# Rounding and rescaling the first quantised activations on ScalarE instead of VectorE

## The chip, the cores and the metric

The kernel runs on one core of a Trainium2 chip. A core has five engines that work in parallel and wait for each other by semaphores: TensorE (PE in the profile: matrix products and transposes, with PEld for loading its weights), VectorE (DVE), ScalarE (ACT), GpSimd (POOL) and SyncE (SP, which here only issues transfers). The metric is the time of one execution in device microseconds (us), the median of three runs.

## What is computed

There are 64 sequences of 64 tokens with 256 channels, so 4096 tokens. Two residual blocks follow each other. The part that matters here is the beginning of the first block:

```python
def act_quant(x):
    scale = 127.0 / jnp.clip(jnp.max(jnp.abs(x), axis=-1, keepdims=True), 1e-05)
    return jnp.clip(jnp.round(x * scale), -128, 127) / scale

def bit_linear(x, w):            # act_quant(x) times the weight rounded to -1, 0, 1 and a scale
    ...
y = jnp.clip(einsum(x * styles, weight) * dcoefs + bias, -256, 256)
h = bit_linear(y, w1)            # 256 -> 1024
h = silu(depthwise_conv1d(h, conv_w, conv_b))
x = x + bit_linear(h, w2)        # 1024 -> 256
```

The second block has a low-rank product per sequence, a product with a ternary weight, GELU, a layer norm over 1024 channels, a ternary product back to 256 channels, and the residual sum.

## The kernel before

The 4096 tokens are cut into eight groups of 512. A group is four tiles of 128 tokens, so y, the clipped and modulated input, is a tile of 128 partitions x 4 x 256 numbers. The program is a hand-written software pipeline of steps s = -1 to 9. In step s four groups are at work: group a = s + 1 is modulated and quantised, group b = s goes through the first product, the convolution, SiLU and the second quantisation, group d = s - 1 through the second product, the low-rank product and GELU, and group e = s - 2 through the last product and the norm. Each engine has its own function `step`, in which its calls stand in a fixed order, and it runs them strictly in that order. Steps 2 to 5 are a hardware loop, the others are written out. Step -1 has only a, step 0 has a and b, step 1 has a, b and d, steps 2 to 6 have all four, and later steps have no a.

The path of y within a step is this. DVE multiplies two products into y (`demodulate`, L779), clips it to +-256 (`clip`, L786), and takes the largest absolute value per token (L789). `quantise` works out the factor y_stat[3] = 127 / max (L796 to L800), its inverse (L802) and y_back (L808). Then come eight passes of 128x256: four multiply a tile by y_stat[3] and add 12582912 (`ROUND`), which rounds in float32 (L804), four subtract it and multiply by y_back (L813). Each of the last four raises `xq_ready`. TensorE waits for all four and transposes y into two banks, gbank0 and gbank1 (`transpose_xq`, L1174); the second bank also has to be free of z, so it waits for `z_split` of group d. ScalarE copies each bank rounded to xq_hi (`high_xq`, L592), and DVE subtracts to get the rest, xq_lo (`low_part`, L821). Both go into the first product of the next step (`hidden`, L1195).

Around it, ScalarE's order in a step is: taps and SiLU of b, `take_x1t` (two copies, L544), `load_table(Gelu)` (L596: a dummy call of GELU on one column, so that the table of GELU is loaded ahead of its use), `take_z` (two copies to z_tok, L560), `high_z` (z_parts, L551), `high_xq`, four GELUs (L529), `take_scale` (L571), four GELUs, `cast_hidden` (four casts, L582), `load_table(Silu)`. In step -1 three calls on weights stand ahead of `high_xq` (`round_weight`, L481, and two `weight_sum`, L474), in step 0 the 30 decoder copies of `take_unit` (L490).

DVE's order behind `quantise` is: `ln_tile` of e, the first half of `hidden_max` (L846, the largest value of b's hidden activations, 2.3 us per half), `split_z` (L899, waits for z_parts), `finish_tile` of e (L937), `low_part` 0, the second half of `hidden_max`, `ln_tile`, `hidden_scale` (starts with L854), `low_part` 1, and then the rounding of the hidden activations (L875, which waits for `take_scale`).

TensorE's order there is: `transpose_x1` (L1251), the low-rank product (L1264), `spread_z` (L1280, waits for z_tok), `transpose_xq`, four products ahead of GELU (`fc`, L1300), products of e (`project`, L1311), `transpose_max` (L1209, waits for both halves of `hidden_max` and for `low_part` 0), more of `project`, `spread_scale` (L1218, waits for `hidden_scale`), and then the last four `fc` with `project` between them. In step 0 the sums of the projection weight (L1098) stand between L1174 and L1209.

Of the kernel before, what the change touches and what calls it, by code (L numbers as in the profile page):

```python
# [22 lines left out]
P = 128  # L23
# [4 lines left out]
def adaln_ffn_program(  # L28
# [42 lines left out]
    with ExitStack() as ctx:  # L71
        def sb(name, shape, dt=F32):
            return ctx.enter_context(nc.sbuf_tensor(name, shape, dt))
# [44 lines left out]
        y = sb("y", [P, TT, C])  # L118
        y_stat = sb("y_stat", [P, 5, TT])
        y_back = sb("y_back", [P, TT])  # L120
        xq_hi = sb("xq_hi", [P, CK, GT], F32R)
        xq_lo = sb("xq_lo", [P, CK, GT], F32R)
        cv = sb("cv", [P, 4, GT])
# [337 lines left out]
        def _(act):  # L461
# [76 lines left out]
            def take_x1t(g):  # L538

                n = num(g)  # L540
                for k in range(CK):
                    act.wait_ge(x1t_psum, 2 * n + k + 1)
                    wait_past(act, z_psum, n)
                    nc.scalar.activation(x1_t[:, k, :], gbank[k][:, :], ACT.Copy).then_inc(x1t_ready, 1)  # L544
# [8 lines left out]
            def take_z(g):  # L553

                n = num(g)
                act.wait_ge(zt_psum, n + 1)
                wait_past(act, z_psum, n)
                for h in range(2):
                    rows = slice(h * SEQ, (h + 1) * SEQ)
                    nc.scalar.activation(  # L560
                        z_tok[rows, :, :, :],
                        gbank[0][rows, 0:TT * 2 * KP].rearrange("p (t b r) -> p t b r", t=TT, b=2)[:, :, h, :]
                        .unsqueeze(2).broadcast_to([SEQ, TT, P // KP, KP]),
                        ACT.Copy).then_inc(z_taken, 1)
# [8 lines left out]
            def cast_hidden(g):  # L573
# [6 lines left out]
                for t in range(TT):  # L580
# [2 lines left out]
                                         hq_int[:, t * P:(t + 1) * P, :].rearrange("p t c -> p c t"), ACT.Copy)\  # L583
                      .then_inc(hq_ready, 1)

            def high_xq(g):

                n = num(g)
                for k in range(CK):
                    act.wait_ge(xqt_psum, 2 * n + k + 1)  # L590
                    wait_past(act, h_psum, HC * n)
                    nc.scalar.activation(xq_hi[:, k, :], gbank[k][:, :], ACT.Copy).then_inc(xq_hi_ready, 1)  # L592

            def load_table(function):

                nc.scalar.activation(unused[:, :], minus_half[:, :], function)  # L596

            def step(j, s):
                _, a, b, d, e = stages(j, s)
                setup = s if isinstance(j, int) else None  # L600
                if setup == 0:
                    round_weight(1, "w2")
                for c in range(HC):
                    if b is not None:
                        centre_tap(num(b), c)
                    if setup == 0 and c == 2:
                        weight_sum(3, "proj")
                    if c in (2, 4) and a is not None:
                        take_demod(a, c // 2 - 1)
                    if b is not None and c >= 2:  # L610
                        silu(num(b), c - 2)
                    if e is not None and (b is not None or d is not None):
                        square_chunk(e, c)
                if b is not None:
                    silu(num(b), HC - 2)
                    silu(num(b), HC - 1)
                if setup == 0:
                    for unit in range(4, UNITS):
                        take_unit(unit)
                if setup == -1:  # L620
                    round_weight(0, "w1")
                    weight_sum(1, "w2")
                    weight_sum(2, "fc")
                if d is not None:
                    take_x1t(d)
                    load_table(ACT.Gelu)
                    take_z(d)
                    high_z(d)
                if a is not None:
                    high_xq(a)  # L630
                if d is not None:
                    for c in range(HC // 2):
                        gelu_chunk(d, c)
                        if b is None:
                            square_chunk(d, c)
                if b is not None:
                    take_scale(b)
                if d is not None:
                    for c in range(HC // 2, HC):
                        gelu_chunk(d, c)  # L640
                        if b is None:
                            square_chunk(d, c)
                if b is not None:
                    cast_hidden(b)
                    load_table(ACT.Silu)
# [6 lines left out]
        def _(dve):  # L652
# [129 lines left out]
            def clip(g):  # L782

                n = num(g)
                dve.wait_ge(y_scaled, 2 * n + 2)
                nc.vector.tensor_scalar(y[:, :, :], y[:, :, :], 256.0, -256.0, ALU.min, ALU.max)\  # L786
                  .then_inc(y_clipped, 1)
                dve.wait_ge(y_clipped, n + 1)
                nc.vector.tensor_reduce(y_stat[:, 0, :], y[:, :, :], AX_X, ALU.max,  # L789
                                        apply_absolute_value=True).then_inc(y_maxed, 1)  # L790

            def quantise(g):

                n = num(g)
                dve.wait_ge(y_maxed, n + 1)
                nc.vector.tensor_scalar(y_stat[:, 1, :], y_stat[:, 0, :], 1e-5, None, ALU.max).then_inc(y_scale, 1)  # L796
                dve.wait_ge(y_scale, 5 * n + 1)
                nc.vector.reciprocal(y_stat[:, 2, :], y_stat[:, 1, :]).then_inc(y_scale, 1)
                dve.wait_ge(y_scale, 5 * n + 2)
                nc.vector.tensor_scalar(y_stat[:, 3, :], y_stat[:, 2, :], 127.0, None, ALU.mult).then_inc(y_scale, 1)  # L800
                dve.wait_ge(y_scale, 5 * n + 3)
                nc.vector.reciprocal(y_stat[:, 4, :], y_stat[:, 3, :]).then_inc(y_scale, 1)  # L802
                for t in range(TT):
                    nc.vector.tensor_scalar(y[:, t, :], y[:, t, :], y_stat[:, 3, t:t + 1], ROUND, ALU.mult,  # L804
                                            ALU.add).then_inc(y_rounded, 1)
                    if t == 0:
                        dve.wait_ge(y_scale, 5 * n + 4)
                        nc.vector.tensor_scalar(y_back[:, :], y_stat[:, 4, :], wstat[:, 0, 3:4], None, ALU.mult)\  # L808
                          .then_inc(y_scale, 1)
                dve.wait_ge(y_scale, 5 * n + 5)  # L810
                for t in range(TT):
                    dve.wait_ge(y_rounded, TT * n + t + 1)
                    nc.vector.tensor_scalar(y[:, t, :], y[:, t, :], -ROUND, y_back[:, t:t + 1], ALU.add,  # L813
                                            ALU.mult).then_inc(xq_ready, 1)

            def low_part(g, k):

# [638 lines left out]
```

## Time and profile before

| | |
|---|---|
| median of three runs | 437.69 us (437.5 to 440.33) |
| profiled execution: own time | 440.97 us |
| profiled execution: span from first to last instruction | 439.2 us |
| mean granted clock of TensorE | 0.928 of full speed |
| TensorE busy (PE) | 369.3 us, 84% of the span |
| DVE busy | 317.4 us, 72% |
| ScalarE busy | 298.5 us, 68% |
| GpSimd busy | 142.4 us, 32% |

The profile is of one execution. Busy time is a sum over the whole span, and no engine is busy throughout; which engine is waited for has to be read from the timeline of a step. The sums of the prediction are made against the profiled execution, whose own time lies 3.28 us above the median.

### The profile page before, as it was taken

The numbers are of one execution on the slowest core, as the hardware profiler recorded it, in microseconds if no ns is written. First come the engines' busy times: TensorE is split into PE (matmuls) and PEld (weight loads), VectorE is DVE, ScalarE is ACT, GpSimd is POOL, SyncE is SP. The second block draws the span as 40 slices with busy tenths as digits, with TensorE's granted clock in tenths as the row PEclk, the third lists the DMA queues.
The fourth block names the chain that finished last, engine by engine and source line by source line (L and its number), as shares of the span: only waits on it lengthen the run. The fifth ranks groups of instructions, "written<-read, shape, count | busy, mean of one in ns | idle before, by whom it ended". The sixth has DMA issues, their size and how long they took to land. (4 is left out here: it accounts for less than half of the span.)

```text
span 439.2 us, 6287 instructions
## 1 busy us (share of the span) xinstructions
PE 369.3 (84%) x1914; PEld 304.3 (69%) x1914; DVE 317.4 (72%) x611; ACT 298.5 (68%) x442; POOL 142.4 (32%) x157
## 2 busy tenths in 40 slices
PE   2729978986679988898989898989898969888996
PEld 1518777755457877687768686868687757677785
DVE  2585798859866996698678867886789768764442
ACT  1278782955399748984898489848984799475610
POOL 2123750071006510660157115801460146040011
PEclk9977998996588999899989998999899989997999
DMA  7980029000000003000200011001000100010011
GB/s 234 444 335 3 1 66 341 24 1 0 1 0 3 1 0 93 5 0 1 85 11 0 0 57 39 0 0 48 1 1 1 48 0 3 0 49 1 0 49 48
DMA packets 13416, 21.92 MB, mean 50 GB/s; under 512 B 1744, under 2 KB 10576, under 8 KB 12752
## 3 DMA queue, kind: packets, MB, share of 16 engines
q1 hardware_dynamic: 12816, 21.42, 13.7%
q10 hardware_dynamic: 576, 0.20, 0.4%
q8 instruction: 12, 0.20, 0.2%
q14 instruction: 12, 0.10, 0.1%
HBM read 17.42 MB, written 4.19 MB: 49 GB/s over the span
## 5 line engine op out<-in xcount | busy, mean ns | idle before, releaser
L1311 PE MATMUL pbank<-wst,gelu 128*128 128x258 f32 x512 | 129.4, 387 | 0.4
L1311 PEld LDWEIGHTS pbank<-wst,gelu 128*128 128x128 f32 x512 | 93.6, 191 | 12.7 <-issue 0.5
L829 DVE SCALAR_TENSOR_TENSOR cv<-hbank,convw_s,cv 128x504 f32<-128x504 f32 x64 | 47.4, 742 | 56.0 <-ACT cv L504 55.6
L511 ACT ACTIVATE hid<-cv 128x512 f32<-128x512 f32 x64 | 75.3, 1176 | 3.8 <-DVE cv L837 3.7
L408 POOL TENSOR_TENSOR rstd<-ln_stat,minus_half 128x1 f32<-128x1 f32 x32 | 22.3, 697 | 134.8 <-DVE ln_stat L928 134.8
L1195 PE MATMUL hbank<-xq_hi,w1q 128*128 128x512 f32 x128 | 45.8, 440 | 17.4 <-DVE cv L837 15.9
L504 ACT ACTIVATE cv<-hbank,convb_s,convw_s 128x512 f32<-128x512 f32 x64 | 49.2, 773 | 13.9 <-PE hbank L1195 13.5
L422 POOL TENSOR_TENSOR square_sum<-square_sum,square 128x512 f32<-128x512 f32 x36 | 46.0, 1279 | 31.7 <-ACT square L536 31.3
L837 DVE SCALAR_TENSOR_TENSOR cv<-hbank,convw_s,cv 128x504 f32<-128x504 f32 x64 | 47.0, 734 | 0.0
L529 ACT ACTIVATE gelu<-hbank 128x512 f32<-128x512 f32 x64 | 35.4, 601 | 12.6 <-PE hbank L1300 12.6
L536 ACT ACTIVATE square<-gelu 128x512 f32<-128x512 f32 x64 | 40.9, 646 | 3.9 <-DVE square_sum L909 3.5
L1195 PE MATMUL hbank<-xq_lo,w1q 128*128 128x512 f32 x128 | 43.1, 420 | 0.0
L875 DVE TENSOR_TENSOR cv<-hid,cv 128x1024 int8<-128x1024 f32 x32 | 37.6, 1221 | 1.6 <-ACT cv L571 1.3
L1195 PEld LDWEIGHTS hbank<-xq_hi,w1q 128*128 128x128 f32 x128 | 22.1, 200 | 23.6 <-DVE cv L837 18.9
L846 DVE TENSOR_REDUCE cv<-hid 128x256 f32<-128x2048 f32 x16 | 36.4, 2277 | 0.0
L1156 PE MATMUL gbank<-modw_s,xm 128*128 128x256 f32 x112 | 34.4, 440 | 1.2 <-DVE y L779 1.0
L582 ACT ACTIVATE hq<-cv 128x1024 bf16<-128x1024 int8 x32 | 33.7, 1132 | 1.4 <-DVE cv L875 1.4
L1241 PE MATMUL gbank<-w2q,hq 128*128 128x256 bf16 x256 | 30.9, 275 | 1.2 <-ACT hq L582 1.2
L366 POOL TENSOR_TENSOR xm<-xt_in,style 128x512 f32<-128x512 f32 x16 | 16.3, 1040 | 45.2 <-PE gbank L1158 27.3
L1195 PEld LDWEIGHTS hbank<-xq_lo,w1q 128*128 128x128 f32 x128 | 25.7, 201 | 6.3
L1241 PEld LDWEIGHTS gbank<-w2q,hq 128*128 128x128 bf16 x256 | 24.0, 99 | 8.0 <-issue 4.0
L1300 PE MATMUL hbank<-z_parts,g_parts 128*128 128x512 f32 x64 | 27.7, 505 | 1.1 <-DVE z_parts L899 1.1
(149 smaller groups left out, 600.8 us busy)
## 6 DMA issues: line engine op xcount, KB each, us to landing
xt_in<-in_x_t SPq DMA_DIRECT2D x8, 512.0 KB, 8.0
xs<-in_x SPq DMA_DIRECT2D x8, 512.0 KB, 8.1
xs<-in_dec_w SPq DMA_DIRECT2D x1, 3840.0 KB, 17.9
out<-xs SPq DMA_DIRECT2D x7, 512.0 KB, 3.2
hid<-in_w_t SPq DMA_DIRECT2D x2, 1024.0 KB, 10.8
gelu<-in_fc_t SPq DMA_DIRECT2D x1, 1024.0 KB, 11.3
gelu<-in_proj_t SPq DMA_DIRECT2D x1, 1024.0 KB, 19.3
modw_s<-in_mod_w SPq DMA_DIRECT2D x1, 256.0 KB, 3.0
```

The costliest lines, as they stand in the source:

```text
L422: nc.gpsimd.tensor_tensor(total, total, square[:, c % 4, :], ALU.add)\
L504: nc.scalar.activation(cv[:, c % 4, :], hbank[c % 4][:, :], ACT.Identity, bias=convb_s[:, c:c + 1], scale=convw_s[:, c, 1:2]).then_inc(tap ...
L511: nc.scalar.activation(hid[:, :, c], cv[:, c % 4, :], ACT.Silu).then_inc(silu_done, 1)
L529: nc.scalar.activation(gelu[:, p, c, :], hbank[c % 4][:, :], ACT.Gelu).then_inc(gelu_done, 1)
L536: nc.scalar.activation(square[:, c % 4, :], gelu[:, p, c, :], ACT.Square).then_inc(square_done, 1)
L829: nc.vector.scalar_tensor_tensor(out=o[:, :, 1:SEQ], in0=h[:, :, 0:SEQ - 1], scalar=convw_s[:, c, 0:1], in1=o[:, :, 1:SEQ], op0=ALU.mult, ...
L837: nc.vector.scalar_tensor_tensor(out=o[:, :, 0:SEQ - 1], in0=h[:, :, 1:SEQ], scalar=convw_s[:, c, 2:3], in1=o[:, :, 0:SEQ - 1], op0=ALU.mu ...
L846: nc.vector.tensor_reduce(hid_max[:, half], hid[:, half, :], AX_X, ALU.max, apply_absolute_value=True).then_inc(hid_maxed, 1)
L875: nc.vector.tensor_tensor(hq_int[:, at, :], hid[:, at, :], scale_b[:, at].unsqueeze(2).broadcast_to([P, P, HC]), ALU.mult)\
L1195: mm = nc.tensor.matmul(hbank[c % 4][:, :], w1q[:, k, c * P:(c + 1) * P], q[:, k, :], start=(m == 0), stop=(m == len(parts) - 1))
L1241: mm = nc.tensor.matmul(gbank[u][:, h * C:(h + 1) * C], hq[:, c, t * P:(t + 1) * P], w2q[:, c, :], start=(c == 0), stop=(c == HC - 1))
L1311: nc.tensor.matmul(pj[:, 0:C + 2], gelu[:, p, c, t * P:(t + 1) * P], wst[:, c, :], start=(c == 0), stop=(c == HC - 1))
```

## The change

The rounding of y is moved from DVE to ScalarE. DVE's `quantise` stops after the factors, y_stat[3] and y_back. ScalarE copies each tile of y times y_stat[3] into a new tile y_int of int8 (`round_y`, where the conversion rounds), and then copies y_int times y_back back into y (`scale_y`), raising `xq_ready`. Four copies each, of 128x256. `round_y` is called for the first two tiles between `take_x1t` and `take_z`, for the other two between `take_z` and `high_z`; `scale_y` stands behind `high_z`. `load_table(Gelu)` moves from ahead of `take_z` to behind `scale_y`, ahead of `high_xq`.

```diff
+        y_int = sb("y_int", [P, TT, C], INT8)
...
+            def round_y(g, tiles):
+
+                n = num(g)
+                act.wait_ge(y_scale, 5 * n + 3)
+                wait_past(act, xq_ready, TT * n)
+                for t in tiles:
+                    nc.scalar.activation(y_int[:, t, :], y[:, t, :], ACT.Copy, scale=y_stat[:, 3, t:t + 1])\
+                      .then_inc(y_rounded, 1)
+
+            def scale_y(g):
+
+                n = num(g)
+                act.wait_ge(y_scale, 5 * n + 5)
+                for t in range(TT):
+                    act.wait_ge(y_rounded, TT * n + t + 1)
+                    nc.scalar.activation(y[:, t, :], y_int[:, t, :], ACT.Copy, scale=y_back[:, t:t + 1])\
+                      .then_inc(xq_ready, 1)
...
                 if d is not None:
                     take_x1t(d)
+                if a is not None:
+                    round_y(a, range(0, 2))
+                if d is not None:
+                    take_z(d)
+                if a is not None:
+                    round_y(a, range(2, TT))
+                if d is not None:
+                    high_z(d)
+                if a is not None:
+                    scale_y(a)
+                if d is not None:
                     load_table(ACT.Gelu)
-                    take_z(d)
-                    high_z(d)
                 if a is not None:
                     high_xq(a)
...
                 dve.wait_ge(y_scaled, 2 * n + 2)
+                wait_past(dve, xq_ready, TT * n)
                 nc.vector.tensor_scalar(y[:, :, :], y[:, :, :], 256.0, -256.0, ALU.min, ALU.max)\
...
-                for t in range(TT):
-                    nc.vector.tensor_scalar(y[:, t, :], y[:, t, :], y_stat[:, 3, t:t + 1], ROUND, ALU.mult,
-                                            ALU.add).then_inc(y_rounded, 1)
-                    if t == 0:
-                        dve.wait_ge(y_scale, 5 * n + 4)
-                        nc.vector.tensor_scalar(y_back[:, :], y_stat[:, 4, :], wstat[:, 0, 3:4], None, ALU.mult)\
-                          .then_inc(y_scale, 1)
-                dve.wait_ge(y_scale, 5 * n + 5)
-                for t in range(TT):
-                    dve.wait_ge(y_rounded, TT * n + t + 1)
-                    nc.vector.tensor_scalar(y[:, t, :], y[:, t, :], -ROUND, y_back[:, t:t + 1], ALU.add,
-                                            ALU.mult).then_inc(xq_ready, 1)
+                dve.wait_ge(y_scale, 5 * n + 4)
+                nc.vector.tensor_scalar(y_back[:, :], y_stat[:, 4, :], wstat[:, 0, 3:4], None, ALU.mult)\
+                  .then_inc(y_scale, 1)
```

What ScalarE has in a row in step 1 before, from the copies of x_t to the GELUs (the same order as in the loop's steps, which differ in the index arithmetic between the calls):

```order
L544 ACTIVATE x_t<-gbank 128x512 [waits x1t_psum] x2
L596 ACT_TABLE_LOAD
L596 ACTIVATE unused<-minus_half 128x1
L560 ACTIVATE z_tok<-gbank 64x512 [waits zt_psum]
L560 ACTIVATE z_tok<-gbank 64x512
L551 ACTIVATE z_parts<-gbank 128x512 [waits z_psum]
L592 ACTIVATE xq_hi<-gbank 128x512 [waits h_psum,xqt_psum] x2
L529 ACTIVATE gelu<-hbank 128x512 [waits f_psum] x4
```

The same stretch of step 1 with the change (line numbers are those of the new program: L593 is `round_y`, L602 `scale_y`, L615 `load_table`):

```order
L545 ACTIVATE x_t<-gbank 128x512 [waits x1t_psum] x2
L593 ACTIVATE y_int<-y,y_stat 128x256 [waits xq_ready,y_scale]
L593 ACTIVATE y_int<-y,y_stat 128x256
L561 ACTIVATE z_tok<-gbank 64x512 [waits zt_psum]
L561 ACTIVATE z_tok<-gbank 64x512
L593 ACTIVATE y_int<-y,y_stat 128x256 [waits xq_ready,y_scale]
L593 ACTIVATE y_int<-y,y_stat 128x256
L552 ACTIVATE z_parts<-gbank 128x512 [waits z_psum]
L602 ACTIVATE y<-y_int,y_back 128x256 [waits y_rounded,y_scale]
L602 ACTIVATE y<-y_int,y_back 128x256 [waits y_rounded] x3
L615 ACT_TABLE_LOAD
L615 ACTIVATE unused<-minus_half 128x1
```

The two roundings stand on either side of z_tok, the scaled copies behind z_parts, and the table load with its dummy call has moved from ahead of z_tok to the place between the scaled copies and xq_hi.

ScalarE in step -1 before, at the weights (wsum and hq are the sums and the rounded copies of the weights):

```order
L481 ACTIVATE hq<-hid,wstat 128x2048 [waits wscale_step]
L474 ACTIVATE hq,wsum<-hid 128x2048 [waits ld_w2]
L474 ACTIVATE hq,wsum<-gelu 128x2048 [waits ld_fc,wsum_ready]
L592 ACTIVATE xq_hi<-gbank 128x512 [waits xqt_psum,wsum_ready]
L592 ACTIVATE xq_hi<-gbank 128x512 [waits xqt_psum]
```

The same place with the change:

```order
L475 ACTIVATE hq,wsum<-gelu 128x2048 [waits ld_fc,wsum_ready]
L593 ACTIVATE y_int<-y,y_stat 128x256 [waits y_scale,wsum_ready]
L593 ACTIVATE y_int<-y,y_stat 128x256
L593 ACTIVATE y_int<-y,y_stat 128x256 [waits y_scale]
L593 ACTIVATE y_int<-y,y_stat 128x256
L602 ACTIVATE y<-y_int,y_back 128x256 [waits y_rounded,y_scale]
L602 ACTIVATE y<-y_int,y_back 128x256 [waits y_rounded] x3
L611 ACTIVATE xq_hi<-gbank 128x512 [waits xqt_psum] x2
```

All eight copies stand in a row between the last weight sum and xq_hi. In step 0 they stand in the same way between the 30 decoder copies and xq_hi.

## Rows read from the trace of the kernel before

**Rows 1.** Timeline, ScalarE, step 2: start, length (us), engine, line, operation [idle before <-releaser].
```profile
148.42 1.10 ACT L544 ACTIVATE x_t<-gbank 128x512 f32<-128x512 f32 x2
149.54 1.28 ACT L596 ACT_TABLE_LOAD   x1
150.84 0.20 ACT L596 ACTIVATE unused<-minus_half 128x1 f32<-128x1 f32 x1
151.70 1.21 ACT L560 ACTIVATE z_tok<-gbank 64x512 f32<-64x512 f32 x2 [0.66 <-PE gbank L1264]
154.23 0.60 ACT L551 ACTIVATE z_parts<-gbank 128x512 fp32r<-128x512 f32 x1 [1.33 <-PE gbank L1280]
155.54 0.60 ACT L592 ACTIVATE xq_hi<-gbank 128x512 fp32r<-128x512 f32 x1 [0.71 <-PE gbank L1174]
...
163.18 0.60 ACT L571 ACTIVATE cv<-gbank 128x512 f32<-128x512 f32 x1 [3.27 <-PE gbank L1218]
```
**Rows 2.** Timeline, DVE, step 2.
```profile
150.25 0.44 DVE L800 TENSOR_SCALAR y_stat<-y_stat 128x4 f32<-128x4 f32 x1
...
155.85 0.69 DVE L899 TENSOR_TENSOR z_parts<-gbank,z_parts 64x512 fp32r<-64x512 f32 x1
...
156.98 0.68 DVE L821 TENSOR_TENSOR xq_lo<-gbank,xq_hi 128x512 fp32r<-128x512 f32 x1
157.57 2.28 DVE L846 TENSOR_REDUCE cv<-hid 128x256 f32<-128x2048 f32 x1
```
**Rows 3.** Timeline, TensorE, step 2.
```profile
154.82 0.60 PE L1174 MATMUL gbank<-ident,y 128*128 128x128 f32 x4
156.69 0.63 PE L1174 MATMUL gbank<-ident,y 128*128 128x128 f32 x4 [1.27 <-DVE z_parts L899]
...
160.49 0.60 PE L1209 MATMUL gbank<-ident,cv 128*128 128x128 f32 x4
```
**Rows 4.** Groups of DVE: line, operation, count | busy us, mean ns | idle before.
```profile
L804 DVE TENSOR_SCALAR y<-y,y_stat 128x256 f32<-128x256 f32 x32 | 9.6, 344 | 0.0
...
L813 DVE TENSOR_SCALAR y<-y,y_back 128x256 f32<-128x256 f32 x32 | 9.1, 351 | 0.0
```
**Rows 5.** Groups of ScalarE: calls with and without a scale operand.
```profile
L481 ACT ACTIVATE hq<-hid,wstat 128x2048 int8<-128x2048 f32 x2 | 4.0, 2002 | 1.2 <-DVE wstat L712 1.2
L474 ACT ACTIVATE hq<-hid 128x2048 bf16<-128x2048 f32 x2 | 3.8, 1909 | 1.9 <-DMA hid<-in_w_t 1.9
...
L468 ACT ACTIVATE demod_b<-demod_b 128x256 f32<-128x256 f32 x1 | 0.4, 416 | 5.9 <-DVE demod_b L673 5.9
```
**Rows 6.** Timeline, ScalarE and DVE, step 1.
```profile
110.28 0.60 ACT L551 ACTIVATE z_parts<-gbank 128x512 fp32r<-128x512 f32 x1 [2.17 <-PE gbank L1280]
...
113.66 0.69 DVE L821 TENSOR_TENSOR xq_lo<-gbank,xq_hi 128x512 fp32r<-128x512 f32 x1
```
**Rows 7.** Timeline, all engines, step -1.
```profile
28.43 0.19 ACT L474 ACTIVATION_READ_ACCUMULATOR hq<-gelu 128x1 f32 x1
...
29.46 1.97 PE L1174 MATMUL gbank<-ident,y 128*128 128x128 f32 x8 [2.44 <-DVE y L813]
...
32.84 1.22 PE L1195 MATMUL hbank<-xq_hi,w1q 128*128 128x512 f32 x2 [1.41 <-DVE xq_lo L821]
```
**Rows 8.** Timeline, ScalarE, TensorE and DVE, step 0.
```profile
59.22 6.27 ACT L490 ACTIVATE u_all<-hbank,decb_s 128x64 f32<-128x64 f32 x30
...
65.42 1.97 PE L1174 MATMUL gbank<-ident,y 128*128 128x128 f32 x8 [2.91 <-DVE y L813]
...
71.97 0.69 DVE L854 TENSOR_REDUCE h_stat<-gbank 128x4 f32<-128x512 f32 x1 [1.62 <-PE gbank L1209]
```
**Rows 9.** Windows: stretch, length, busy of PE, PEld, DVE, ACT, POOL; clock; DMA.
```profile
156.00:158.00 2.00, 1.31 (x8) 1.21 (x9) 1.97 (x4) 0.78 (x3) 0.00 (x0) 1.00 0.00 0
174.00:176.00 2.00, 0.54 (x3) 0.11 (x1) 1.55 (x3) 2.00 (x4) 0.18 (x1) 1.00 0.82 261
...
178.00:180.00 2.00, 1.56 (x4) 1.18 (x4) 1.44 (x3) 2.00 (x4) 1.27 (x1) 0.50 0.01 4
```

## The prediction

> **What bounds the kernel now.** In the table of busy time TensorE leads, yet the chain of waits runs through four engines in turn, so I read the timeline of one middle step (s = 2, from 146 us; steps 2 to 6 repeat it to within 0.2 us), one engine after the other.
>
> ScalarE first [rows 1]. It copies x_t until 149.52, loads the GELU table (1.28) and makes a dummy call (0.20) while it would wait anyway for the low-rank product, copies z_tok at 151.70 and z_parts at 154.23 to 154.83, and xq_hi at 155.54. After its four GELUs it stands 3.27 us until TensorE has spread the hidden scale (L1218 to L571). So late in the step it is that scale which everybody waits for.
>
> The scale's way back: L1218 needs DVE's scale chain, that needs the transposed maxima (L1209), and those need DVE's second `hidden_max`. DVE [rows 2] does `split_z` at 155.85, `low_part` 0 at 156.98 and the second `hidden_max` at 157.57, which ends at 159.85. TensorE [rows 3] starts L1209 at 160.49, 0.64 us after that end, since its own queue brings it there no sooner: ahead of it stand the second y transposes, which waited 1.27 us for `split_z` and started at 156.69. So two paths nearly tie: DVE (159.85 and a handover) and TensorE (160.49). DVE has 0.59 us to spare if 0.05 is left for the handover.
>
> **What is taken away.** Per group DVE loses eight passes, 0.34 to 0.35 us each [rows 4]. They overlap slightly, so DVE comes some 2.0 us sooner to what stands behind. The new waits on earlier work (`clip` for the scaled copies of the group before) were met a step earlier and cost nothing.
>
> **What is added: price of one copy.** No 128x256 Copy with a scale operand stands in the trace. From [rows 5]: at 2048 columns the call with a scale operand (L481) takes 2.00, one without (L474) 1.91, so the operand costs 0.10. A call of 256 columns without operand (L468) takes 0.42, which makes 0.51 with it; a straight line from 2048 columns (1.91) to 512 columns (0.60, z_parts in [rows 1]) gives 0.38 at 256, and 0.48 with it. I take 0.49. The next call starts 0.10 before the end of the last (two x_t copies in 1.10, one of that shape takes 0.60), so copies follow each other at 0.39: four take 3 x 0.39 + 0.49 = 1.66, eight 3.22. The bounds are the nearest rows on both sides: a call of 256 columns without operand (0.42, step 0.32) gives 1.38 and 2.66; a call of 512 columns (0.60, step 0.50) gives 2.10 and 4.10. The value lies nearer the lower one, as the width does.
>
> **What is moved.** The table load no longer stands in ScalarE's idle time after x_t, but behind the four scaled copies and ahead of `high_xq`; the new program has the load there (its rows stand with the change), and [rows 1] show that ScalarE has no wait left to hide it in.
>
> **Step by step.**
>
> Middle steps (2 to 6). The factor y_stat[3] is ready at 150.69 [rows 2]; the first two roundings run from 150.8 to 151.7 in the gap ahead of z_tok, which needs TensorE until 151.70 anyway. The other two fit into the 1.3 us between z_tok and z_parts. These four are free: the cover is the wait for the low-rank product, and 0.1 us of it is left. The scaled copies are not covered: z_parts ends at 154.83, the copies run from 154.73 to 156.39, the table load to 157.69, the dummy to 157.91, xq_hi 0 from 157.81 to 158.41 (before: 156.14). On DVE `low_part` 0 stands ahead of the second `hidden_max`. DVE is there at 156.0 (`split_z` at 154.86, then the 1.13 to `low_part` as before), 1.0 sooner than before, and then waits to 158.44. The second `hidden_max` ends at 158.44 + 0.59 + 2.28 = 161.31, which is 1.46 later than before. Of that 0.59 is the slack found above: L1209 starts at 161.36 and not 160.49, **0.87 us later**. TensorE's own path does not overtake it: transposes at 156.44 and 156.93, and the 3.80 from the second of them to L1209 as before gives 160.73. Behind L1209 everything is in the order of before and waited for (scale chain, L1218, the last GELUs, the casts, the next step's taps), so the 0.87 goes into the period. Five such steps: 4.35.
>
> Step 1 [rows 6] has neither project products nor `finish_tile` in the way, and I give its DVE path no slack: z_parts ends at 110.88, copies to 112.44, load and dummy to 113.96, xq_hi 0 to 114.46; `low_part` 0 starts at 114.48 and not 113.66: **0.82**.
>
> Step -1 has no z, hence no gap to hide in. ScalarE [rows 7] is in its weight sums until 28.62, and the eight copies are queued behind them. Eight copies: 31.84, and the transposes start at 31.89 and not 29.46: **2.43**. They are waited for (TensorE stood 2.44 for y, then 1.41 for xq_lo before its first hidden matmul).
>
> Step 0 likewise [rows 8]: the 30 decoder copies hold ScalarE until 65.49; eight copies end at 68.61, transposes at 68.66 and not 65.42: **3.24**. TensorE waited 2.91 for y there, DVE then 1.62 for what stands behind the transposes. No wait in these rows names a transfer, so nothing else fills this time.
>
> Sum: 2.43 + 3.24 + 0.82 + 4.35 = 10.84 us. The span goes from 439.2 to 450.0, the profiled execution's own time from 440.97 to 451.8. That execution was 3.3 us above the median, so for the median I predict 437.69 + 10.84 = **448.5 us**. With the lower price of a copy the setup steps take 1.12 less and each of the six others 0.28 less (8.0 in all, 445.7); with the upper one 1.76 and 0.44 more (15.2, 452.9). That is the forecast's own range.
>
> One rule of the Trainium skill would make the moved load dearer: "ScalarE: Activation LUTs", section "What ACT_TABLE_LOAD costs", puts a drain of about 1.38 us on top of a load. The load in [rows 1] starts 0.02 after the copies ahead of it and the dummy 0.02 behind it, so this trace does not show one; with it the sum would be six times 1.38 longer (456.8).
>
> **The rivals.**
>
> Faster: DVE is the bound, and the 2.0 us that it gains reach the end. For it speaks that DVE is busy almost without a break from `clip` to the second `hidden_max`. `split_z` would come 0.95 sooner (z_parts allows it from 154.86), the transposes and L1209 with it: 0.95 x 5, and in step 1 up to the whole 2.0; if setup waits hid the other copies too, 437.7 - 6.7 = 431.0. It decides at one point: xq_hi 0 has to end by 157.5 in a middle step, 0.9 before my figure. Against it is the order itself, in which `low_part` 0 waits for ScalarE. The Trainium skill speaks for this one ("Perfetto Trace Analysis", "Optimizing Scalar/DVE Operations": with DVE saturated, moving work to Scalar may make sense). DVE is not saturated here by its busy share, so the trace bears the rule out little. Chance 0.03.
>
> No change: half of the lateness in the middle steps is absorbed, and the setup steps hide theirs behind something that I take for waiting on them; 437.7 + 5 x 0.4 = 440. The waits in [rows 7, 8] name y itself and what is made of it. Chance 0.07.
>
> Slower still: the clock. TensorE's idle stretch ahead of the y transposes grows from 1.27 to about 1.6 us (154.82 to 156.44), and a second one of 0.6 opens ahead of L1209. In [rows 9] the granted clock stayed at full speed (1.00, 2.4 GHz) with the first gap of before, but fell to half (0.50, 1.2 GHz) in 178 to 180 after 0.54 us of work in 174 to 176. If half of the 4.3 us from the transposes to L1209 (156.44 to 160.73) ran at half speed, TensorE would come to L1209 at 162.9 and not 161.36, 1.5 more per middle step: 456.0. Chance 0.14. The drain above gets 0.01.
>
> **How the numbers follow.** The forecast has 0.75. Its own range with a little on each side, down toward no change and up to a clock that falls in one step or so, is 444.5 to 453.0, and leaves out about 2 in 10. About 1% is what a measurement of this kernel can tell from no change: slower by more than that (over 442.1) 0.90, same 0.07, faster 0.03.
>
> **What would show it.** Right: the y_int and y copies near 0.49; in each middle step the load about 1.6 us behind z_parts; DVE waiting some 2.4 us for xq_hi ahead of `low_part` 0; L1209 late by 0.9, directly behind `hidden_max`; first transposes near 31.9, and near 71 in step 0 (68.7 and the shift of 2.4). DVE's busy time falls by some 18 us, ScalarE's grows by about 26. Wrong: L1209 still 0.6 behind `hidden_max`, a clock of 0.50 between the y transposes and L1209, setup transposes that start late with nobody waiting, or copies outside 0.42 to 0.60.

## The result and the profile after

| | before | after |
|---|---|---|
| median | 438.12 us (437.5 to 440.33, 4 runs) | 448.03 us (445.36 to 451.4, 4 runs) |
| ratio, 95% interval | | 1.0228 (1.0188 to 1.0269) |
| profiled execution, own time and span | 440.97, 439.2 | 446.58, 444.8 |
| mean granted clock | 0.928 | 0.931 |

The change makes the kernel 2.3% slower. Busy time of the profiled execution after, from the page:

```profile
PE 366.1 (82%) x1914; PEld 300.3 (68%) x1914; DVE 301.7 (68%) x547; ACT 323.2 (73%) x506; POOL 143.2 (32%) x157
```

DVE lost 15.7 us, ScalarE gained 24.7. The new copies, from the view of the tile y (count, shortest, median and longest duration in ns, first and last start):

```profile
L593 ACT ACTIVATE y_int<-y,y_stat x32: 492/507/757, 25.4 to 337.6; 128x256 int8<-128x256 f32 x32
L602 ACT ACTIVATE y<-y_int,y_back x32: 492/495/743, 27.0 to 340.1; 128x256 f32<-128x256 int8 x32
```

Step 2, ScalarE, answering to [rows 1] (the step begins 3.77 us later here):

```profile
152.19 1.11 ACT L545 ACTIVATE x_t<-gbank 128x512 f32<-128x512 f32 x2
154.59 0.91 ACT L593 ACTIVATE y_int<-y,y_stat 128x256 int8<-128x256 f32 x2 [1.29 <-DVE y_stat L829]
155.47 1.21 ACT L561 ACTIVATE z_tok<-gbank 64x512 f32<-64x512 f32 x2
156.71 0.91 ACT L593 ACTIVATE y_int<-y,y_stat 128x256 int8<-128x256 f32 x2
158.01 0.60 ACT L552 ACTIVATE z_parts<-gbank 128x512 fp32r<-128x512 f32 x1 [0.39 <-PE gbank L1300]
158.50 1.69 ACT L602 ACTIVATE y<-y_int,y_back 128x256 f32<-128x256 int8 x4
160.21 1.28 ACT L615 ACT_TABLE_LOAD   x1
161.50 0.20 ACT L615 ACTIVATE unused<-minus_half 128x1 f32<-128x1 f32 x1
161.61 1.06 ACT L611 ACTIVATE xq_hi<-gbank 128x512 fp32r<-128x512 f32 x2
...
168.00 0.60 ACT L572 ACTIVATE cv<-gbank 128x512 f32<-128x512 f32 x1 [3.38 <-PE gbank L1238]
```

The roundings lie on both sides of z_tok and the waits for z_tok and z_parts have shrunk from 0.66 and 1.33 us to nothing and 0.39. From 158.01 to 162.67 ScalarE has no gap: z_parts, scaled copies, load, dummy, xq_hi. DVE and TensorE in the same step, answering to [rows 2] and [rows 3]:

```profile
158.64 0.69 DVE L919 TENSOR_TENSOR z_parts<-gbank,z_parts 64x512 fp32r<-64x512 f32 x1 [0.99 <-ACT z_parts L552]
...
162.32 0.69 DVE L841 TENSOR_TENSOR xq_lo<-gbank,xq_hi 128x512 fp32r<-128x512 f32 x1 [2.47 <-ACT xq_hi L611]
162.93 2.27 DVE L866 TENSOR_REDUCE cv<-hid 128x256 f32<-128x2048 f32 x1
```
```profile
160.24 1.09 PE L1194 MATMUL gbank<-ident,y 128*128 128x128 f32 x8 [1.48 <-ACT y L602]
...
165.26 0.66 PE L1229 MATMUL gbank<-ident,cv 128*128 128x128 f32 x4 [0.58 <-DVE cv L866]
```

DVE gained its 2 us and now waits longer than that: 0.99 for z_parts, then 2.47 for xq_hi. L1229 (the old L1209) used to come late because TensorE's own queue reached it last; now it waits for the second `hidden_max`. The setup steps -1 and 0, ScalarE and TensorE, answering to [rows 7] and [rows 8]:

```profile
25.16 0.19 ACT L475 ACTIVATION_READ_ACCUMULATOR hq<-gelu 128x1 f32 x1
25.38 1.70 ACT L593 ACTIVATE y_int<-y,y_stat 128x256 int8<-128x256 f32 x4
26.98 1.69 ACT L602 ACTIVATE y<-y_int,y_back 128x256 f32<-128x256 int8 x4
...
58.15 6.27 ACT L491 ACTIVATE u_all<-hbank,decb_s 128x64 f32<-128x64 f32 x30
64.01 1.94 ACT L593 ACTIVATE y_int<-y,y_stat 128x256 int8<-128x256 f32 x4
65.60 1.93 ACT L602 ACTIVATE y<-y_int,y_back 128x256 f32<-128x256 int8 x4
```
```profile
28.73 1.97 PE L1194 MATMUL gbank<-ident,y 128*128 128x128 f32 x8 [4.78 <-ACT y L602]
...
67.58 1.97 PE L1194 MATMUL gbank<-ident,y 128*128 128x128 f32 x8 [6.16 <-ACT y L602]
```

TensorE's wait for y has grown from 2.44 to 4.78 and from 2.91 to 6.16. The first `clip` of this execution began at 20.64 and that of before at 23.91, so times in step -1 compare after adding 3.27.

That earlier start is also why the two profiled spans differ by 5.6 us only. Measured from each start of `clip` to the next, the intervals after are longer by 2.20 and 3.13 (setup), 1.71, 1.33, 0.68, 0.26 and 0.14, and the rest behind the last `clip` is shorter by 0.58: 8.87, less the 3.27. The shrinking series is not the change. From `clip` to L1209 or L1229 each middle step is 0.78 to 1.00 longer (table below); from there to the next `clip` steps 4 and 5 are 0.73 and 0.75 us *shorter* than before, though the change moves no work in that stretch. What differs there is the clock: behind the L1209 of step 4 before, it falls to 0.50 (columns as in [rows 9]), and in the changed kernel it stays at 1.00 throughout these two steps.

```profile
266.00:268.00 2.00, 1.97 (x7) 1.41 (x7) 1.72 (x3) 2.00 (x4) 0.57 (x2) 0.64 0.00 0
268.00:270.00 2.00, 2.00 (x6) 1.64 (x7) 1.39 (x2) 2.00 (x4) 1.14 (x2) 0.51 0.00 0
```

The last experiments take this up.

Starts of `clip` to starts of L1209 (L1229), and from there to the next `clip`, in us, worked out from the timelines; steps 2 to 6 (2 to 5 in the last row) as means. The columns behind "after" are runs that are described below:

| | before | after | load late | no passes | hybrid | before, filled | after, filled |
|---|---|---|---|---|---|---|---|
| step 0, to L1209 | 12.49 | 15.62 | 16.02 | 10.05 | 13.78 | 12.48 | 16.10 |
| step 1 | 15.62 | 16.46 | 16.29 | 13.92 | 15.79 | 15.61 | 16.48 |
| steps 2 to 6 | 13.15 | 14.07 | 13.48 | 12.12 | 12.26 | 13.17 | 14.07 |
| steps 2 to 5, L1209 to next clip | 31.36 | 31.02 | 31.11 | 32.00 | 31.36 | 30.51 | 30.55 |

### The profile page after: what moved, and what is told of

Read it like the earlier page. It is cut to its first block and busy times, and to the rows that moved or that the text cites. A ratio compares the mean times of both kernels' runs of the same rounds, so it can differ in the third digit from the quotient of the medians.

```text
span 444.8 us, 6306 instructions
## 1 busy us (share of the span) xinstructions
PE 366.1 (82%) x1914; PEld 300.3 (68%) x1914; DVE 301.7 (68%) x547; ACT 323.2 (73%) x506; POOL 143.2 (32%) x157
## 5 line engine op out<-in xcount | busy, mean ns | idle before, releaser
L1215 PE MATMUL hbank<-xq_hi,w1q 128*128 128x512 f32 x128 | 46.7, 448 | 17.5 <-DVE cv L857 16.1
L1176 PE MATMUL gbank<-modw_s,xm 128*128 128x256 f32 x112 | 32.6, 423 | 2.3 <-DVE y L807 2.2
L1261 PE MATMUL gbank<-w2q,hq 128*128 128x256 bf16 x256 | 31.8, 280 | 1.3 <-ACT hq L583 1.2
```

The source lines that it names most:

```text
L1215: mm = nc.tensor.matmul(hbank[c % 4][:, :], w1q[:, k, c * P:(c + 1) * P], q[:, k, :], start=(m == 0), stop=(m == len(parts) - 1))
L1261: mm = nc.tensor.matmul(gbank[u][:, h * C:(h + 1) * C], hq[:, c, t * P:(t + 1) * P], w2q[:, c, :], start=(c == 0), stop=(c == HC - 1))
```

## The experiments

The kernel before was timed anew beside each group of runs: 438.73 us (21 runs) beside the first four, 438.47 (11) beside the next four and 438.99 (23) beside the last three.

**Setup back on DVE.** Steps -1 and 0 (groups 0 and 1) keep the passes, all else is as changed.

```diff
             def round_y(g, tiles):
                 n = num(g)
+                if isinstance(n, int) and n < 2:
+                    return
...
             def scale_y(g):
                 n = num(g)
+                if isinstance(n, int) and n < 2:
+                    return
...
+                if isinstance(n, int) and n < 2:
+                    for t in range(TT):
+                        nc.vector.tensor_scalar(y[:, t, :], y[:, t, :], y_stat[:, 3, t:t + 1], ROUND, ALU.mult,
+                                                ALU.add).then_inc(y_rounded, 1)
...
+                    return
```

> In steps -1 and 0 (the first two groups) DVE keeps its eight passes and ScalarE makes no copies; steps 1 to 6 are as in the changed kernel. If the setup steps cost 2.4 and 3.2 us because nothing covers the eight copies there, this is 5.7 us faster than the changed kernel: about 442.3 (ratio to the kernel before 1.010), and the y transposes of step 0 start about 35.9 us after those of step -1, as before, instead of 38.9. If the copies in the setup steps were hidden and all of the loss lies in the middle steps, it stays at 448.

Measured 444.08 us (442.66 to 445.36), ratio 1.0136 (1.0105 to 1.0167). By the times the setup steps are some 4.0 of the 9.9, less than the 5.7 expected. In the profiled execution of this run, whose step 0 has the passes of before, that step still takes 13.76 from `clip` to L1209 where before took 12.49: the granted clock is at 0.50 for longer there (61 to 68 us; before 65 to 69), and the sums of the projection weight take 5.60 us and not 4.32. So 1.3 us of the gain in step 0 was lost again to the clock in this execution. The hybrid's 13.78 in the table is the same case.

**Load behind xq_hi.**

```diff
-                if d is not None:
-                    load_table(ACT.Gelu)
                 if a is not None:
                     high_xq(a)
+                if d is not None:
+                    load_table(ACT.Gelu)
```

> The changed kernel with the load of the GELU table moved from ahead of high_xq to behind it; all else as changed. If the load and its dummy call ahead of xq_hi hold DVE's low_part 0, xq_hi 0 follows the transposes at once, low_part 0 and the second hidden_max come 0.7 us sooner, the transposes of the maxima (L1229 in the changed kernel) are waited for by 0.1 us or not at all, and six steps gain about 0.75 each: about 443.5. The GELUs start 1.4 us later, inside ScalarE's wait of 3.4 us for the scale. If the scaled copies alone make the lateness, nothing changes (448).

Measured 443.09 us (441.25 to 445.06), ratio 1.0108 (1.0073 to 1.0142): the time that was expected, though the intervals gave less than the 0.75 per step it was added up from. ScalarE and DVE in step 3:

```profile
204.32 0.60 ACT L552 ACTIVATE z_parts<-gbank 128x512 fp32r<-128x512 f32 x1 [0.32 <-PE gbank L1300]
204.81 1.69 ACT L602 ACTIVATE y<-y_int,y_back 128x256 f32<-128x256 int8 x4
207.33 1.09 ACT L611 ACTIVATE xq_hi<-gbank 128x512 fp32r<-128x512 f32 x2 [0.83 <-PE gbank L1194]
208.44 1.28 ACT L615 ACT_TABLE_LOAD   x1
```
```profile
208.06 0.69 DVE L841 TENSOR_TENSOR xq_lo<-gbank,xq_hi 128x512 fp32r<-128x512 f32 x1 [1.90 <-ACT xq_hi L611]
```

xq_hi now waits for TensorE's transposes (0.83) instead of standing behind the load, and DVE's wait falls from 2.47 to 1.90. The lateness at L1229 falls from 0.91 to 0.32 per middle step: some 0.6 of it is the place of the load, 0.3 the scaled copies. Step 1 gains 0.17. That is 3.1 us for the five middle steps and step 1, and the rest of the 4.9 between the medians is not in these stretches.

**Both at once**, the two edits above in one kernel.

> Both edits: setup steps on DVE, and the load behind high_xq. If the two causes are separate they add up: 448 - 5.7 - 4.5 = 437.8, the time of the kernel before, although DVE does six times eight passes less. The theory that DVE is the bound wants clearly less than the kernel before, by 0.95 in each middle step and up to 2 in step 1: 431.

Measured 436.98 us (433.9 to 440.07), ratio 0.9973 (0.9944 to 1.0002). The two together take the loss away; the 431 of the theory that DVE bounds the kernel does not come.

**ScalarE's copies in the setup steps alone**, the program of before elsewhere.

```diff
             def round_y(g, tiles):
                 n = num(g)
+                if not (isinstance(n, int) and n < 2):
+                    return
...
+                if not (isinstance(n, int) and n < 2):
+                    for t in range(TT):
+                        nc.vector.tensor_scalar(y[:, t, :], y[:, t, :], y_stat[:, 3, t:t + 1], ROUND, ALU.mult,
+                                                ALU.add).then_inc(y_rounded, 1)
...
-                if d is not None:
-                    take_z(d)
...
                     load_table(ACT.Gelu)
+                    take_z(d)
+                    high_z(d)
```

> The complement: the eight copies on ScalarE in steps -1 and 0 only; from step 1 on everything as in the kernel before (passes on DVE, load ahead of take_z). By my sum 437.7 + 5.7 = 443.4 (ratio 1.013), with the y transposes of step 0 about 38.9 us after those of step -1. If the setup copies are hidden, 437.7.

Measured 440.69 us (439.58 to 443.43), ratio 1.0065 (1.0041 to 1.0089): 2.0 us, where 5.7 was expected. The setup intervals did grow, by 2.81 and 3.52 (34.93 to 37.74, 42.14 to 45.66). But from the L1209 of step 1 to the next `clip` this execution is 1.9 us shorter than before, and behind the last `clip` 2.8 us shorter, with not one instruction changed there. The low-rank product in step 8, here and in the kernel before:

```profile
400.94 2.00 PE L1297 MATMUL gbank<-u_all,x_t 128*128 128x64 f32 x16 [1.79 <-ACT x_t L545]
```
```profile
399.23 3.29 PE L1264 MATMUL gbank<-u_all,x_t 128*128 128x64 f32 x16 [1.78 <-ACT x_t L544]
```

The same products after the same wait take 3.29 us in one execution and 2.00 in the other. Before showed a granted clock of 0.50 (1.2 GHz) through 400 to 405, this one 1.00 (2.4 GHz). So a stall that occurs in both lets the clock fall in one and not in the other. This product alone makes 1.3 of the 2.8 us, more than the change costs in a middle step.

**What the freed DVE time could be worth.** The passes are left out and no copies replace them.

```diff
-                for t in range(TT):
-                    nc.vector.tensor_scalar(y[:, t, :], y[:, t, :], y_stat[:, 3, t:t + 1], ROUND, ALU.mult,
-                                            ALU.add).then_inc(y_rounded, 1)
...
-                    nc.vector.tensor_scalar(y[:, t, :], y[:, t, :], -ROUND, y_back[:, t:t + 1], ALU.add,
-                                            ALU.mult).then_inc(xq_ready, 1)
+                nc.vector.tensor_scalar(y_stat[:, 1, :], y_back[:, :], 1.0, None, ALU.mult).then_inc(xq_ready, TT)
```

> Edit: the kernel before without its eight DVE passes and without any copies in their place, so the rounding of y is left out of the computation and the rest stays. It asks what the DVE time that the change gave back could have been worth at most. Theory (the queue order decides, and behind DVE stand z_parts and TensorE): the two setup steps come 2.0 us sooner each, step 1 between 1 and 2, the five middle steps 0.95 each, since split_z cannot start before z_parts is there; 4.0 + 1.5 + 4.75 = about 10, so 428 to 430 beside 438.7. Rival (the DVE time was covered in the middle steps all along): only the setup steps gain, 434 to 435. Rival (DVE is the bound everywhere): 2.0 in each of the eight steps, 422.5.

Measured 427.76 us (426.96 to 429.48), ratio 0.9756 (0.973 to 0.9783), just below the first theory's figures. DVE in step 3:

```profile
189.87 2.28 DVE L839 TENSOR_REDUCE cv<-hid 128x256 f32<-128x2048 f32 x1
192.75 0.69 DVE L892 TENSOR_TENSOR z_parts<-gbank,z_parts 64x512 fp32r<-64x512 f32 x1 [0.60 <-ACT z_parts L551]
```

`split_z` waits 0.60 for z_parts, and `low_part` 0 behind it 0.28 for xq_hi, so a middle step can take only 1.03 of the 2.0 us (13.15 to 12.12 in the table). That is all that DVE had to give in a middle step. The changed kernel takes 14.07 there, so its copies and the moved load cost 1.95 beside a kernel that has neither passes nor copies.

**Half of the change** (the hybrid): setup on DVE, the four roundings on ScalarE from step 1 on, the four rescaling passes on DVE ahead of `split_z`, the load behind xq_hi.

```diff
-                if a is not None:
-                    scale_y(a)
...
+            def scale_y(g):
...
+                    nc.vector.tensor_scalar(y[:, t, :], y_int[:, t, :], y_back[:, t:t + 1], None, ALU.mult)
...
+                if a is not None:
+                    scale_y(a)
                 if b is not None and d is not None:
                     split_z(d)
```

> Edit: half of the change. The setup steps -1 and 0 stay on DVE as before. From step 1 on ScalarE makes the four roundings in its idle gaps on both sides of z_tok, DVE makes the four rescaling passes (from y_int, between the first half of hidden_max and split_z), no copy stands behind z_parts, and the table load stands behind high_xq. Theory: the roundings are free on ScalarE and DVE gains their 1.0 us, of which the middle steps take about 0.9 (split_z and the second transposes sooner, xq_hi right behind them): 5 x 0.9 + 1.0 = 5.5 less, about 433. Rival (the first y transposes, which now wait for passes that stand behind hidden_max, come later and take the place of the wait for split_z): no change, 437 to 439. Rival (any part of the rounding on ScalarE costs): slower, over 441.

Measured 434.53 us (433.36 to 436.49), ratio 0.9923 (0.9892 to 0.9953): 0.8% faster than the kernel before, and so faster than the changed one. DVE in step 3:

```profile
195.82 1.13 DVE L849 TENSOR_SCALAR y<-y_int,y_back 128x256 f32<-128x256 int8 x4
196.98 0.69 DVE L935 TENSOR_TENSOR z_parts<-gbank,z_parts 64x512 fp32r<-64x512 f32 x1
...
198.50 0.69 DVE L857 TENSOR_TENSOR xq_lo<-gbank,xq_hi 128x512 fp32r<-128x512 f32 x1 [0.31 <-ACT xq_hi L604]
```

Four passes in 1.13 and 0.31 of waiting stand where the change waits 2.47. L1209 comes 0.89 sooner per middle step; of the 4.5 that this makes some 3.4 (by the ratio) to 3.9 (by the medians) arrived. The 1.0 that step 1 was to gain did not come: 15.79 from `clip` to L1209, against 15.62 before.

**Holding the clock, before.** TensorE gets products that nobody reads, ahead of two kinds of stall: twelve in each of steps 2 to 7, where it waits for the convolution, and eleven once in step 8, ahead of the low-rank product.

```diff
+            def keep_busy(g, bank, count):
+                pe.wait_ge(pbank_free, TT * num(g) + 1 + bank)
+                for _ in range(count):
+                    nc.tensor.matmul(pbank[bank][:, 384:512], ident[:, :], ident[:, :], start=True, stop=True)
...
                     if b is not None:
                         hidden(b, c, not isinstance(j, int) or s >= 2)
+                    if c == 3 and b is not None and e is not None:
+                        keep_busy(e, 0, 12)
...
+                if b is None and d is not None and e is not None:
+                    keep_busy(e, 1, 11)
                 if d is not None:
                     low_rank(d)
```

> Edit: the kernel before with idle-time matmuls whose result nobody reads: twelve 128x128 products of the identity on TensorE ahead of the fourth chunk of the convolution of each step with all four groups, and eleven ahead of the low-rank product of step 8. They go where the trace shows the granted clock falling to 0.50 in some executions and not in others. If those two gaps are what makes the clock fall, it stays at 1.00 there, 0.7 us come back in each of five steps and 2.8 us in step 8: about 432, and the runs lie closer together than 437.5 to 440.3. If the fall has another cause, the time stays at 438 to 440 or grows by the time of the products that is not idle.

Measured 432.55 us (431.81 to 435.65), ratio 0.9892 (0.9857 to 0.9927). A window of the convolution in this kernel (columns as in [rows 9]), and the product behind the filled stall:

```profile
178.00:180.00 2.00, 1.96 (x13) 1.37 (x12) 1.32 (x3) 2.00 (x4) 1.29 (x1) 1.00 0.00 0
```
```profile
174.43 0.72 PE L1195 MATMUL hbank<-xq_hi,w1q 128*128 128x512 f32 x2
```

The fall that [rows 9] show at 178 to 180 is gone, with every other one between 122 and 350 us, and from L1209 to the next `clip` a middle step takes 30.51 instead of 31.36. Work that computes nothing makes the kernel 1.1% faster. In step 7 the twelve products leave 1.63 us of the wait, and there the clock still fell:

```profile
348.86 0.72 PE L1195 MATMUL hbank<-xq_hi,w1q 128*128 128x512 f32 x2 [1.63 <-DVE cv L837]
```
```profile
352.00:353.00 1.00, 1.00 (x6) 0.70 (x5) 0.56 (x1) 1.00 (x3) 0.33 (x1) 0.50 0.00 0
```

The runs did not come to lie closer together, as was expected: two of the six are near 435.

**Holding the clock, after**: the same products in the changed kernel.

> Edit: the changed kernel with the same idle-time matmuls. If the direct cost of the change is what the steps' intervals showed (2.2 and 3.1 in setup, 0.84, and 0.9 in each of five steps, 10.7 in all), this one lies 10.7 above the kernel before with the same matmuls, and the profiled executions differ by about as much as the medians: about 443. If the clock falls are part of the price of the change, the distance shrinks to some 6 (the difference of the two first profiled executions).

Measured 445.03 us (443.7 to 446.39), ratio 1.0153 (1.0123 to 1.0183). Beside the filled kernel before that is 12.5 us more by the medians and 11.4 by the ratios, which leave some 2 us either way, against the 10.7 expected. The intervals of the two profiled executions say where: step -1 2.86, step 0 3.61, step 1 0.87 (at L1229), the middle steps 0.99, 0.86, 0.99, 0.87, 0.79 (4.50): 11.8 together. Between the two fillings the stretch from L1229 to the next `clip` is the same again (30.51 and 30.55), so the lateness is passed on whole. The profiled spans lie 13.1 apart: behind the L1229 of step 6, a stretch that the fillers cover only in part, there are 1.9 us more (the clock falls at 374 to 378 there, in the filled kernel before at 350 to 354), and on the way from step 1 to step 2 0.95 less.

**Setup alone, clock held**: the copies in the setup steps alone, with the same products.

> Edit: ScalarE's copies only in the setup steps -1 and 0 (as in setup_act_only), with the idle-time matmuls that held the clock. The two fill kernels' steps put the price of the change at 2.9 in step -1 and 3.6 in step 0, and setup_act_only showed the same lateness in its intervals while its time grew by only 2.0. If the rest was given back by clock falls that did not come (step 8, step 1), it shows here, where the falls of the convolution and of step 8 are gone from both: 432.6 + 6.5 = 439. If later steps take up the lateness whatever the clock does, 434.5.

Measured 438.85 us (436.36 to 441.36), ratio 0.999 (0.9961 to 1.0018). The setup intervals grow over the filled kernel before by 2.83 and 3.50, and the medians (438.85 and 432.55, from different groups of runs) lie the same 6.3 apart. That agreement is partly luck: by the ratios the distance is 4.3, with some 2 either way, beside 2.8 with some 1 either way without the fillers. So the cost of the setup steps is read from the intervals, 6.3 in both pairs. That the clock gave back the rest without the fillers is seen in the one profiled execution above; the times of the runs alone do not show it.

**Load behind xq_hi, clock held.** Two edits from above together.

> Edit: the changed kernel with the GELU table load behind high_xq, with the idle-time matmuls. Theory: of the 0.92 us by which a middle step is late, 0.56 is the load in front of xq_hi and 0.36 the scaled copies; five steps give 2.8 back and step 1 some 0.2, 445.0 - 3.0 = 442. If the load's place is what the middle steps lose altogether, 440.5; if the load behind xq_hi delays the GELUs by as much as it sets xq_hi free, 445.

Measured 441.62 us (439.75 to 444.45), ratio 1.007 (1.0042 to 1.0098): 3.4 less than the filled kernel after (445.03, from the group of runs before this one), near the 3.0 expected.

**Hybrid, clock held**: the hybrid with the same products.

> Edit: the hybrid (setup on DVE; from step 1 on ScalarE rounds in its gaps, DVE rescales, load behind high_xq) with the idle-time matmuls. Each middle step comes to transpose_max 0.89 sooner in the hybrid's intervals; if that is direct and the clock is what kept part of it back, it is 5 x 0.89 = 4.4 below the kernel before with the same matmuls: 428. If the convolution's stretches absorb it, 431 to 432.

Measured 429.76 us (428.81 to 430.08), ratio 0.9793 (0.9754 to 0.9832), the fastest but for the kernel without the passes. The gain over the filled kernel before, which is from another group of runs, is 2.8 by the medians and 4.3 by the ratios, with some 2 either way, so the times do not tell whether the 4.4 arrived. In the profiled executions a middle step is 0.9 shorter as it should be (12.26 and 30.51 us); the copies put L1209 in step 1 0.2 later, and the stretch behind the last `clip` came out 0.9 longer (112.0 against 111.1).

## Why the prediction was right, and where it was off

**Price of a copy**: right but for step 0. 492 ns at the least against 0.49; four in a row 1.69 to 1.70 against 1.66. The Trainium skill ("ScalarE: Activation LUTs", "What ACT_TABLE_LOAD costs") gives 186 + 93 + 0.833 ns per column for a call with a scale operand, an estimate of 492 at 256 columns, and the trace agrees with it outside step 0. In step 0 each of the eight copies took 733 to 757 ns, beyond the 0.42 to 0.60 that the prediction allowed. They still followed each other every 0.40 us, so four took 1.93 and 1.94, and the end of the row came only some 0.25 later for it. Why they are longer there is open.

**Middle steps**: right in mechanism, and nearly in size: DVE waits 2.47 (2.4 forecast), L1229 is released by `hidden_max` itself, with TensorE idle for 0.58 ahead of it (0.6 forecast), and is 0.91 late (0.87 forecast). The late load was the larger part of it, by the runs with the load behind xq_hi. The roundings are free, as said: ScalarE still waits 0.39 for z_parts.

**Step 1**: 0.84 and 0.87 against 0.82.

**Setup**: the transposes are late by 2.54 and 3.23 against 2.43 and 3.24. But the step that took all behind the transposes to be late by as much, 5.67 together, was too small in most executions: the two intervals grow by 2.86 and 3.61 between the filled kernels, 0.8 more, and by 2.81 and 3.52 with the setup copies alone. In the profiled execution of the change itself they grow by 2.20 and 3.13, so the size differs between executions. What differs with it in step 0 is the clock behind the longer wait. In the filled kernels it is at 0.50 from 67 to 74 us after and from 64 to 67 before, and the sums of the projection weight that follow the transposes take longer:

```profile
72.13 4.67 PE L1118 MATMUL pbank<-wst,ones 128*128 128x256 f32 x16
```
```profile
65.92 4.28 PE L1098 MATMUL pbank<-wst,ones 128*128 128x256 f32 x16
```

The first row is of the filled kernel after, the second of the filled kernel before; their difference of 0.39 is what L1229 of step 0 is late beyond the 3.23 of the transposes. In the profiled execution of the change itself the clock is back at 1.00 by 71, and the sums take 4.21, against 4.32 before.

**Busy time.** DVE's fell by 15.7 and not 18: the 18 added up the rows of [rows 4] with their overlaps, while the 2.0 per group of the same paragraph makes 16. ScalarE's grew by 24.7, against 26.

**The clock** as a rival was put in the wrong place. TensorE's two idle stretches opened nearly as forecast (1.48 and 0.58 us, against 1.6 and 0.6), but between the y transposes and L1229 the clock didn't fall:

```profile
160.00:162.00 2.00, 1.76 (x12) 1.62 (x13) 0.00 (x0) 1.97 (x4) 0.00 (x0) 1.00 0.00 0
162.00:164.00 2.00, 2.00 (x12) 1.76 (x11) 1.68 (x2) 2.00 (x6) 0.00 (x0) 1.00 0.00 0
```

It does matter elsewhere, and the forecast took [rows 9] for a fixed part of the kernel. In the two profiled executions without fillers the lateness in setup, step 1 and the middle steps is 2.20 + 3.13 + 0.84 + 4.58 = 10.75, and the other stretches are 1.9 shorter; the sum had 10.84 and nothing for them. The sum also lies between the 9.9 by which the medians differ and the 12.5 between the filled kernels. That 448.5 came within 0.5 of 448.03 is in part luck: the four runs of the changed kernel lie between 445.36 and 451.4, and the 1.9 was not forecast. Whether the clock gives the changed kernel something back on the whole is not shown, as 9.9 and 12.5 are not apart by more than the runs allow.

**The other rivals.** DVE is not the bound that the rival made of it. Leaving out its passes altogether does give 427.8, but there DVE gets no further ahead than to the wait for z_parts, and in the changed kernel it waits for xq_hi. The point at which the prediction let this rival be decided, xq_hi 0 ending by 157.5, was set too mild: that only takes the loss away, and for L1209 to come 0.95 sooner it would have to end by 156.6 (157.5 and the 0.95 taken off). The trace decides it all the same, as `low_part` 0 started at 158.55 in the times of before (162.32 less 3.77). The table load brings no drain: it begins 0.02 behind the scaled copies and the dummy call 0.01 behind it. The Trainium skill's 1.38 us (same page and section) is not in this trace, and the measurement decides.

## What to carry to other kernels

Before moving work to an engine that is idle more of the time, find the idle stretch that ends before the work's result is needed: here four of eight copies had one and were free, and the other four and a table load that they pushed along cost 1.95 us per middle step beside a kernel with neither, more than the 1.03 that the sender could use. Ask the same of the sender: DVE had 2.0 us less to do per step and could use 1.03. Look at setup steps by themselves: here the eight copies stood behind weight sums and decoder copies with nothing to cover them, and the transposes came 2.54 and 3.23 us later.

## What was not expected of the hardware

The same stall of TensorE lets the granted clock fall in one step and not in another of the same execution. After, the products behind the wait for the convolution, which follow the L1229 of steps 3 and 4:

```profile
227.44 1.15 PE L1215 MATMUL hbank<-xq_hi,w1q 128*128 128x512 f32 x2 [2.10 <-DVE cv L857]
...
272.68 0.74 PE L1215 MATMUL hbank<-xq_hi,w1q 128*128 128x512 f32 x2 [2.07 <-DVE cv L857]
```
```profile
227.00:229.00 2.00, 1.56 (x4) 1.28 (x5) 2.00 (x4) 2.00 (x5) 0.91 (x1) 0.64 0.00 0
...
273.00:275.00 2.00, 1.45 (x8) 1.09 (x7) 1.52 (x3) 2.00 (x4) 0.53 (x2) 1.00 0.00 0
```

2.10 and 2.07 us of waiting, a clock of 0.64 and 1.00 behind them, 1.15 and 0.74 us for the same products. Filling two kinds of stall was worth 5.9 us to the kernel before by the medians (438.47 to 432.55) and 4.7 by the ratio, and about 3 to the changed one (448.03 to 445.03, from different groups of runs). What decides which stall lets the clock fall was not settled. In the five filled kernels no fall follows the stalls that the products fill to the end, those behind the L1209 or L1229 of steps 2 to 5 and the one in step 8. In step 7, where 1.63 or 1.64 us of waiting are left, the clock fell behind it in the filled kernel before and in none of the other four.
